# Top-p graph layer: earlier exponentials in step 0, shorter threshold levels, tie counting by a running sum, rows masked ahead of the branch, and another order of the transposes in step 1

### What does this kernel compute?

```python
def _adj_from_feats(Xa, W1, W2, W3):
    Q = Xa @ W1
    K = Xa @ W3
    logits = Q @ W2 @ K.T / TAU
    order = jnp.argsort(-logits, axis=1)
    vals = jnp.take_along_axis(logits, order, axis=1)
    probs = jax.nn.softmax(vals, axis=1)
    csum = jnp.cumsum(probs, axis=1)
    k_i = jnp.sum(csum < P_TOP, axis=1) + 1
    keep = jnp.arange(n)[None, :] < k_i[:, None]
    ...
    return jax.nn.softmax(masked, axis=1)
...
R = S / jnp.clip(S.sum(axis=1, keepdims=True), 1e-12)
for s in range(STEPS):
    A = _adj_from_feats(Xa, W1, W2, W3)
    Xf = R @ Xf
    Xa = A @ Xa
    Z = Z + (Xf @ U1s[s] + Xa @ U2s[s])
Y = X + Z
return (Y - mu) * jax.lax.rsqrt(var + LN_EPS) * gamma + beta
```

### What was edited?

In step 0 the two halves of the exponentials are issued at m = 9 and 10 in place of 11 and 12. The ScalarE level keeps minus one half of the threshold and needs one small operation less. The tie test is a comparison without accumulator, and the count is the last column of the running sum, which therefore stands ahead of the flags; the four per-quadrant copies and the second reduction go, and the four flags are loaded into registers and added. In step 1 the masking stands ahead of the branch and is done again within it. In step 1 TensorE turns two groups first, and from then on subtracts a group, makes a chunk of logits and turns the next group.

```diff
...
         more_cols = sb("more_cols", [P, 44], f32)
         S_part = [[more_cols[:, 2 * i + h:2 * i + h + 1] for h in range(2)] for i in range(2)]
         above_t, signs = [[more_cols[:, 4 + 2 * k + i:5 + 2 * k + i] for i in range(2)] for k in range(2)]
-        minus_t = [more_cols[:, 8 + i:9 + i] for i in range(2)]
-        act_goal, half_t, short, factor = [more_cols[:, 10 + k:11 + k] for k in range(4)]
+        minus_half = [more_cols[:, 8 + i:9 + i] for i in range(2)]
+        act_goal, spare, short, factor = [more_cols[:, 10 + k:11 + k] for k in range(4)]
         adj_part = [more_cols[:, 15 + h:16 + h] for h in range(2)]
         var_y, root_y, tmp_y, seed_y = [more_cols[:, 17 + k:18 + k] for k in range(4)]
         y_moments = [more_cols[:, 22 + 2 * i:24 + 2 * i] for i in range(2)]
...
                         rows_of_Xa(i, par)
                     if m == 13:
                         rows_of_B(i)
-                    if m in (11, 12) and has(i, 2):
-                        exp(0, i + 2, par, m - 11)
+                    if m in (9, 10) and has(i, 2):
+                        exp(0, i + 2, par, m - 9)
                 if not has(i, 1):
                     rows_of_Xa(i, par)
                     take_xT(T + i)
...
 
             def level(i, par, k):
 
-                step_up = ratio(k + 1)
+                u, step_up = minus_half[par], ratio(k + 1)
                 mean, spread = (step_up + 1 / step_up) / 2, (step_up - 1 / step_up) / 2
                 if k == 0:
                     act.wait_ge(exp_made, 2 * (T + i + 1))
                     nc.scalar.activation(act_goal, S_part[par][0], ACT.Identity, bias=S_part[par][1])
-                nc.scalar.activation(half_t, minus_t[par], ACT.Copy, scale=-0.5)
+                    act.drain()
+                    nc.scalar.activation(act_goal, act_goal, ACT.Copy, scale=P_TOP)
+                    act.drain()
+                nc.scalar.activation(short, u, ACT.Identity, bias=act_goal, scale=float(N))
+                nc.scalar.activation(unread[:, 0:N], E[par][:, 0:N], ACT.Relu, bias=u, scale=0.5, accum_out=above_t[par])
                 act.drain()
-                if k == 0:
-                    nc.scalar.activation(act_goal, act_goal, ACT.Copy, scale=-P_TOP)
-                    act.drain()
-                nc.scalar.activation(short, half_t, ACT.Identity, bias=act_goal, scale=float(N))
-                nc.scalar.activation(unread[:, 0:N], E[par][:, 0:N], ACT.Relu, bias=minus_t[par], accum_out=above_t[par])
+                nc.scalar.activation(unread[:, 0:N], E[par][:, 0:N], ACT.Sign, bias=u, scale=0.5, accum_out=signs[par])
                 act.drain()
-                nc.scalar.activation(unread[:, 0:N], E[par][:, 0:N], ACT.Sign, bias=minus_t[par], accum_out=signs[par])
+                nc.scalar.activation(short, signs[par], ACT.Identity, bias=short, scale=u)
                 act.drain()
-                nc.scalar.activation(short, signs[par], ACT.Identity, bias=short, scale=half_t)
-                act.drain()
-                nc.scalar.activation(factor, short, ACT.Sign, bias=above_t[par])
+                nc.scalar.activation(factor, short, ACT.Sign, bias=above_t[par], scale=-0.5)
                 act.drain()
                 nc.scalar.activation(factor, factor, ACT.Copy, bias=mean, scale=spread)
                 act.drain()
-                nc.scalar.activation(minus_t[par], minus_t[par], ACT.Copy, scale=factor)
+                nc.scalar.activation(u, u, ACT.Copy, scale=factor)
                 act.drain().then_inc(t_moved, 1)
 
             def step1(i, j, par):
...
                 nc.vector.tensor_reduce(col["neg_max"], mx8, AX.X, ALU.max)
                 dve.drain()
                 if s == 1:
-                    nc.vector.memset(minus_t[par], -BOTTOM * ratio(0))
+                    nc.vector.memset(minus_half[par], -BOTTOM * ratio(0) / 2)
                 nc.vector.tensor_scalar(nb[par], col["neg_max"], -1.0 / FS ** 2, math.log(RSC), ALU.mult, ALU.add).then_inc(max_made, 1)
 
             def take_logits(s, i, par):
...
 
 
                 c, n = col, count[:, 0:N]
-                nc.vector.tensor_scalar(n, E[par][:, 0:N], c["v_star"], 0.0, ALU.is_equal, ALU.add, accum_out=c["tmp"])
-                dve.drain()
-                nc.vector.scalar_tensor_tensor(out=c["reach"], in0=c["tmp"], scalar=c["v_star"], in1=c["mass_gt"],
+                nc.vector.tensor_scalar(n, E[par][:, 0:N], c["v_star"], None, ALU.is_equal)
+                dve.drain()
+                nc.vector.tensor_tensor_scan(n, n, n, 0.0, ALU.add, ALU.max)
+                dve.drain()
+                nc.vector.scalar_tensor_tensor(out=c["reach"], in0=count[:, N - 1:N], scalar=c["v_star"], in1=c["mass_gt"],
                                                op0=ALU.mult, op1=ALU.add)
                 nc.vector.tensor_scalar(c["tmp2"], c["mass_gt"], 1 - SLACK, c["goal"], ALU.mult, ALU.is_ge)
                 dve.drain()
...
                 dve.drain()
                 gather_flags()
 
-                nc.vector.tensor_tensor_scan(n, n, n, 0.0, ALU.add, ALU.max)
-
             def gather_flags():
 
-                c = col
                 nc.vector.transpose(flagsT[:, :], flags[:, :])
                 dve.drain()
-                nc.vector.tensor_reduce(c["bad"], flagsT[:, :], AX.X, ALU.max)
-                dve.drain()
-                for q in range(4):
-                    nc.vector.tensor_copy(w_win[0:1, q:q + 1], c["bad"][32 * q:32 * q + 1, :])
-                dve.drain()
-                nc.vector.tensor_reduce(flag_i[0:1, :], w_win[0:1, 0:4], AX.X, ALU.max)
+                nc.vector.tensor_reduce(flag_i[:, :], flagsT[:, :], AX.X, ALU.max)
                 dve.drain()
 
             def any_flag():
 
-                return dve.value_load(flag_i[0:1, 0:1], min_val=0, max_val=1)
+                a, b, c, d = [dve.value_load(flag_i[32 * q:32 * q + 1, 0:1], min_val=0, max_val=1) for q in range(4)]
+                return a + b + c + d
 
             def peel(par):
 
...
             def keep_by_count(s, par):
 
 
-                c = col
-                e, flagged = E[par][:, 0:N], choice[:, 0:N]
                 count_equals(par)
+                if s == 1:
+                    mask_by_count(s, par)
                 with dve.If(any_flag() != 0):
                     peel(par)
                     with dve.If(any_flag() != 0):
...
                     with dve.Else():
                         dve.drain()
                     dve.drain()
+                    if s == 1:
+                        mask_by_count(s, par)
                 with dve.Else():
                     dve.drain()
-                dve.drain()
+                if s == 0:
+                    mask_by_count(s, par)
+
+            def mask_by_count(s, par):
+
+                c = col
+                e, flagged = E[par][:, 0:N], choice[:, 0:N]
                 nc.vector.tensor_tensor(c["tmp"], c["goal"], c["mass_gt"], ALU.subtract)
                 nc.vector.reciprocal(c["tmp2"], c["v_star"])
                 nc.vector.tensor_scalar(c["below"], c["v_star"], 1.0 - 2.0 ** -24, None, ALU.mult)
...
                     nc.vector.memset(c["t"], BOTTOM * ratio(0))
                 else:
                     dve.wait_ge(t_moved, i * LEVELS)
-                    nc.vector.tensor_scalar(c["t"], minus_t[par], -1.0, None, ALU.mult)
+                    nc.vector.tensor_scalar(c["t"], minus_half[par], -2.0, None, ALU.mult)
                 dve.drain()
                 nc.vector.tensor_scalar(c["goal"], S[par], P_TOP, None, ALU.mult)
                 dve.drain()
...
                 if has(i, 2):
                     logits(1, i + 2, j + 1, par, (0, 1))
                 pe.wait_ge(mask_made, T + i + 1)
-                for q in range(NG + 1):
-                    if q < NG:
-                        if q == 0 and not is_tile(i, 0):
-                            pe.wait_ge(lo_left1, i * NG)
-                        if q >= 2:
-                            pe.wait_ge(lo_left1, i * NG + q - 1)
-                        turn_blocks(q % 2, q, EM, turned1)
-                    if q >= 1:
-                        pe.wait_ge(hi_made1, i * NG + q)
-                        subtract_hi((q - 1) % 2, wide_ring[q - 1], q - 1, hi_taken1)
-                    if has(i, 2) and q + 2 < NCH:
-                        logits(1, i + 2, j + 1, par, (q + 2,))
+
+                def turn1(q):
+                    if q == 0 and not is_tile(i, 0):
+                        pe.wait_ge(lo_left1, i * NG)
+                    if q >= 2:
+                        pe.wait_ge(lo_left1, i * NG + q - 1)
+                    turn_blocks(q % 2, q, EM, turned1)
+
+                def take_hi1(q):
+                    pe.wait_ge(hi_made1, i * NG + q + 1)
+                    subtract_hi(q % 2, wide_ring[q], q, hi_taken1)
+
+                turn1(0)
+                turn1(1)
+                take_hi1(0)
+                for q in range(1, NG):
+                    take_hi1(q)
```

(4 more changed lines are left out.)

### Where does the old version spend its time?

The page is one execution under the profiler, slowest core; times in us unless marked ns, Lnnn a source line. Parts: engine busy times, 40 slices in busy tenths (PEclk is TensorE's granted clock), DMA queues, the critical chain, the costliest instruction groups (busy, mean ns, idle before and its releaser), DMA issues.

```text
span 3806.6 us, 46664 instructions
## 1 busy us (share of the span) xinstructions
PE 2950.0 (77%) x13340; PEld 1459.9 (38%) x13340; DVE 2777.8 (73%) x5283; ACT 2078.0 (55%) x3266; POOL 795.8 (21%) x761
## 2 busy tenths in 40 slices
PE   6984898989898989898846545768676867686866
PEld 3442444444444444444422222333333333333332
DVE  3325767677777777777642888888888888888894
ACT  2332444444444444443322685878787878787870
POOL 1220100000010000000000022424242434243442
PEclk8996999999999999999977877889898989898977
DMA  4222222222221212121115100010101010101010
GB/s 164 71 68 88 66 72 86 81 76 89 68 95 65 94 66 91 66 91 67 66 46 194 62 28 28 28 55 27 55 28 55 27 55 28 55 27 55 28 53 17
DMA packets 117265, 245.80 MB, mean 65 GB/s; under 512 B 26932, under 2 KB 43828, under 8 KB 110385
## 3 DMA queue, kind: packets, MB, share of 16 engines
q1 hardware_dynamic: 117040, 243.76, 19.1%
HBM read 150.85 MB, written 92.86 MB: 64 GB/s over the span
## 4 chain that ended last, share of the span: by engine, by line
PE 38%; DVE 37%; issue 7%; DVEq 7%; ACT 3%; DMA 2%; another core or an unknown queue 2%; SPq 1%; POOLq 1%; POOL 0%; ACTq 0%
DVE masked L883 11%; DVE masked L910 6%; PE pL L1263 5%; PE pT L1276 5%; DVE cols L916 4%; PE pR L1291 4%; PE pR L1292 4%; PE pR L1293 4%; PE pZ L1217 3%; DVEq L1046 3%; DVE masked L971 3%; PE pT L1217 3%; DVE masked L1057 2%; DVE U L1059 2%; PE pX L1217 2%
## 5 line engine op out<-in xcount | busy, mean ns | idle before, releaser
L883 DVE SCALAR_TENSOR_TENSOR masked<-E,cols 128x3327 bf16<-128x3327 f32 x213 | 802.1, 3766 | 11.2
L633 ACT ACTIVATE ring<-pT 128x512 f16<-128x512 f32 (+1 forms) x364 | 206.1, 566 | 900.7 <-PE pT L1276 840.7
L1276 PE MATMUL pT<-ident,U 128*128 128x128 f32 x676 | 141.4, 342 | 461.4 <-DVE cols L1100 399.9
L1263 PE MATMUL pL<-K,qs 128*128 128x512 bf16 (+1 forms) x1092 | 337.0, 453 | 194.4 <-DVE E L863 149.2
L863 DVE TENSOR_SCALAR_CACHE_REDUCE E<-pL 128x512 f32<-128x512 f32 (+1 forms) x364 | 231.3, 652 | 229.2 <-PE pL L1263 198.6
L713 ACT ACTIVATE unread<-E,more_cols 128x3327 uint8<-128x3327 f32 x125 | 383.9, 3071 | 8.6
L711 ACT ACTIVATE unread<-E,more_cols 128x3327 uint8<-128x3327 f32 x125 | 381.9, 3055 | 0.0
L1291 PE MATMUL pA<-XA,ring 128*128 128x512 f16 x884 | 337.2, 381 | 0.0
L1292 PE MATMUL pA<-XA,ring 128*128 128x512 f16 x884 | 336.9, 381 | 0.0
L1293 PE MATMUL pA<-XA,ring 128*128 128x512 f16 x884 | 336.7, 381 | 0.0
L1276 PEld LDWEIGHTS pT<-ident,U 128*128 128x128 f32 x676 | 96.2, 173 | 542.9 <-issue 345.4
(11 more groups left out here) (270 smaller groups left out, 6375.5 us busy)
## 6 DMA issues: line engine op xcount, KB each, us to landing
AD<-rt_dram SPq DMA_DIRECT2D x26, 1664.0 KB, 7.2
AD<-in_adj_dram SPq DMA_DIRECT2D x25, 1663.5 KB
rt_dram<-ring SPq DMA_DIRECT2D x156, 256.0 KB, 2.0
zt<-h_plus_z SPq DMA_DIRECT2D x39, 256.0 KB, 2.7
h_plus_z<-XN SPq DMA_DIRECT2D x26, 256.0 KB, 2.2
q_dram<-E SPq DMA_DIRECT2D x26, 256.0 KB, 2.2
unread<-q_dram SPq DMA_DIRECT2D x26, 256.0 KB, 2.7
t_next<-XN SPq DMA_DIRECT2D x26, 256.0 KB, 2.1
```

Source lines behind the costliest of these rows:

```text
L883: nc.vector.scalar_tensor_tensor(out=choice[:, 0:N], in0=E[par][:, 0:N], scalar=c["t"], in1=E[par][:, 0:N], op0=ALU.is_gt, op1=ALU.mult, a ...
L1263: last = nc.tensor.matmul(pL[(par + c) % 2][:, 0:w], qs[par][:, a, :], K[:, c * CHUNK:c * CHUNK + w], start=(a == 0), stop=(a == 2))
L1276: last = nc.tensor.matmul(pT[bank][:, b % GB, :], src[:, b * P:(b + 1) * P], ident[:, :], is_transpose=True, start=(b % GB == 0), stop=Fal ...
```

### How long did it take before?

| | before |
|---|---|
| median of 3 runs | 3807.37 us (3805.22 to 3812.27) |
| profiled execution | 3808.45 us |
| its span | 3806.6 us |
| TensorE busy (matmul) | 2950.0 us, 77% |
| VectorE busy | 2777.8 us, 73% |
| ScalarE busy | 2078.0 us, 55% |
| GpSimd busy | 795.8 us, 21% |

### What was predicted before the run?

Step 1's path through VectorE's search, mask and hand-over and TensorE's turns to the row maximum was taken as the bound; step 0 about 0, then 25 x (1.5 + 2.3) = +95 us gave 3900 us, range 3800 to 3955 us.

### Did it help?

Change in run time: +5.4%.

| | before | after |
|---|---|---|
| median | 3807.03 us (3805.22 to 3812.27) | 4014.62 us (4011.79 to 4020.07) |
| ratio | | 1.0545 (1.0526 to 1.0563) |
| profiled execution | 3808.45 us | 4020.07 us |
| its span | 3806.6 us | 4018.3 us |
| TensorE, VectorE, ScalarE busy | 2950.0, 2777.8, 2078.0 us | 3026.1, 2676.4, 2054.1 us |

VectorE and ScalarE have less to do, and the kernel is 5.45% slower. Nearly all of it lies in step 1. When the last mask of step 0 ended, the kernel after was 5.6 us behind (2004.18 against 1998.54 us). In step 1 two masks 21 tiles apart ended at 2369.70 and 3695.49 us before, at 2402.21 and 3904.62 us after. That is 63.1 us a tile before and 71.5 us after.

A forecast was written before the change was run, and what follows sets the result against it.

The forecast's parts named there:

- TensorE's term: Step 1, TensorE's new order: 0.4 us more a round and a later first chunk, about +2.3 us a tile.
- VectorE's term: Step 1, VectorE: comparison -1.8, copies, second reduction and waits -0.9, exposed branch +4.2, together +1.5 us a tile.

### Why was the prediction wrong?

The main cause is that two parts of the change lengthen the only path of step 1, the one from the search over the mask and the turned groups to the next row maximum, and that one of them, TensorE's new order, also let TensorE's clock stay at its lower level, 1.2 GHz, in most turning phases. With TensorE's order alone put back the kernel took 3905 us in place of 4015, so the order costs 109 us; with the tie count, flags and branch alone put back it took 3934 us, so they cost 81 us; with both back it took 3812 us, which is the time of the kernel before beside it (ratio 0.9997). These differences are good to about 5 us.

The direction and both places were right: slower, by the exposed branch and by the logits between subtraction and turn. The forecast of 3900 us was 115 us short because both terms were mis-sized: 25 x (5.1 - 2.3) = 70 us in TensorE's term and 25 x (3.3 - 1.5) = 45 us in VectorE's.

1. Step 0 was taken as 0, since VectorE would only arrive earlier and wait longer. That holds: with the earlier exponentials and the shorter ScalarE levels alone, 110.3 us of waits for exponentials became 109.7 us of other waits, and the time stayed. Only 7.6 us of them are the longer wait for TensorE's last product that the forecast named; 72.1 us are waits for a ScalarE copy and 30.0 us waits at the start of a search.

2. The comparison without accumulator was estimated at 1.85 us and took 1.96 instead of 3.68 us. The Trainium skill, VectorE: DVE Perf Modes, section Mode 2×_2P, says that a one-source operation on SBUF data makes two results a cycle also at fp32. By that rule, the trace agrees for the form without accumulator, which took about half the time; the form with one took 3.68 us.

3. The branch, once exposed, was to cost 3.6 to 5 us, by estimate 4.2: the 3.6 us of the branch in step 0 and 0.6 us for three more register loads. It costs 6.2 us: a drain holds VectorE's sequencer until the masked product has ended, then four loads of flags take 2.9 us one after the other, and branch and jump 3.1 us. In step 0 the same three extra loads took the branch from 3.6 to 6.3 us, 2.7 us and not 0.6. So VectorE's term was +3.3 us a tile (22.95 us from the threshold to the reciprocal before, 26.28 after), not +1.5. With that drain moved behind the branch, the loads ran under the 3.62 us product and the kernel took 3874 us. The Trainium skill, Runtime: NRT & Kernel Launch, section Instruction fetch mechanics, says that a taken branch whose target is not among the instructions at hand waits for a fetch. By that rule, the 2.4 to 2.7 us of nothing left behind the jump in one copy of the loop's body and 0.19 us in the other would be a fetch and none, and the trace agrees: all 11 tiles of the first of these copies show a packet on the queue of instructions in this wait, and none of the 11 of the second does. The profile does not say which engine a packet is for, and why one copy needs none stays open.

4. The step that failed is TensorE's term, +2.3 us a tile, which came from rounds only 0.4 us longer than before. This took the logits and the turn at 0.81 and 0.66 us, the durations at the upper clock. In the new order every subtraction waits 0.69 us for ScalarE's copy, and in 15 of 20 turning phases the granted clock then stayed at 0.50 (1.2 GHz): logits 1.49 us, turn 1.06 us, round 3.43 us in place of 1.83. In every fourth phase, with the same waits, the clock rose to the upper level, 2.4 GHz, and there the round is 2.16 us, near the 2.2 that the estimate amounts to. The rest of the 8.4 us by which a tile grew, 8.4 - 3.3 = 5.1 us, is this term.

The tiles show the clock's part of it. In one of the two copies of the loop's body a tile took 65.1 us with the old order, 67.5 us with the new one where the clock had risen, and 72.6 us where it had not: 2.4 us for the longer chain, near the forecast, and 5.1 us for the clock. With the drain moved, the two levels also differ by 4 to 6 us a tile, in both copies. So by estimate the clock has 15/20 x 5 = 3.75 of the 5.1 us, some 90 us in 25 tiles, and the longer chain the rest.

That the clock depends on what TensorE does in these waits is shown by adding work: with two matmuls of unused result in each of them the clock was 0.73 to 0.92 in all 20 phases, the round 2.17 us, and the kernel took 3956 instead of 4015 us, 58 us less although the added work has its own cost. What decides that some phases get the upper clock without it was not tested. The Trainium skill, TensorE: Matmul & The Clock Gate, section A second HAM failure mode: psum-queue depth-cycling, tells of a kernel in which small idle times between groups of matmuls make the clock go back and forth. By that rule, the trace agrees in part: with the same small waits 15 phases stayed at the lower level throughout, and five rose.

5. Smaller: the one tile of step 1 that takes the branch is masked twice now; the time to its mask grew by 14.7 us (88.8 to 103.5). The last tile of step 0 also goes through the longer branch; at the end of its mask the kernel after was 5.6 us behind.

### What carries over to other kernels?

Register loads and a branch can run under a long instruction that is still at work, and cost all of their time behind a drain; so put them where the engine has work in hand and no drain in between, and count every load. When an order of work leaves a short wait in each round, read the granted clock of that stretch before pricing its matmuls: durations taken from a stretch at the upper clock need not hold in the new one. An engine's wait is worth its length only if the chain of waits runs through it.

### What did the runs show of the hardware that was not expected?

With one wait of 0.69 us in each round, 15 of 20 turning phases stayed at a granted clock of 0.50 (rounds of 3.43 us) and five rose to 0.89 to 0.91 (rounds of 2.16 us); ten more matmuls a tile in these waits lifted all of them and made the kernel 58 us faster. In the kernel after, it was every fourth phase that got the upper clock. A load of one flag from SBUF into a register of VectorE takes 0.31 to 0.76 us (median 0.52) with 0.18 us of register operations behind it, and four of them do not overlap. With the drain moved, the branch left 0.19 us behind the product in one copy of the loop's body and 2.4 to 2.7 us in the other, and only the other shows a packet on the queue of instructions there; with the drain ahead of it both copies showed 6.0 to 6.3 us, and the packet.
